# Linear attention: query projection with features on partitions instead of transposed rotated queries

### Which function is being tuned?

```python
def _lrpe(t, theta, offset=0):
    n = t.shape[-2]
    idx = (jnp.arange(n) + offset).reshape(1, -1, 1).astype(theta.dtype)
    ang = theta * idx
    return jnp.concatenate([t * jnp.cos(ang), t * jnp.sin(ang)], axis=-1)

q = jax.nn.silu(x @ Wq); k = jax.nn.silu(x @ Wk); v = x @ Wv
split = lambda t: t.reshape(b, n, h, hd).transpose(0, 2, 1, 3)   # 16 heads of 16
q, k, v = (split(q), split(k), split(v))
q = _lrpe(q, theta); k = _lrpe(k, theta)
energy = jnp.einsum('bhnd,bhmd->bhnm', q, k) * mask               # causal
out = jnp.einsum('bhnm,bhmd->bhnd', energy, v)
out = out.transpose(0, 2, 1, 3).reshape(b, n, d) @ Wo
out = out * jax.nn.sigmoid(x @ G1 @ G2)
out = (out - mu) / jnp.sqrt(var + EPS) * gamma + beta
```

### What was edited?

The query columns of the projection are now computed with features on partitions, from a copy `wq` of the weights with even and odd features regrouped; the keys keep tokens on partitions. After SiLU four DMAs copy the queries into `q2`, each feature onto an even and an odd partition, and VectorE multiplies `q2` by a table `by_dim` that has features on partitions, straight into `qT`. The four transposes of the queries and their ScalarE copy are gone. In VectorE's order the query multiplication moves from ahead of the state update to behind the product y and its statistics. In the expert stage VectorE transposes each table tile in 32x32 blocks and four DMAs store it as `by_dim`; gamma and beta are loaded later, since their memory is used for that.

```diff
@@ expert stage: the second table
+        def by_feature(dr, a):
+            return dr.rearrange("(r j) (c b i) -> b j c r i", r=4, c=4, i=BLOCK)[a]
 sync:
+                    for u in turn(h, 8):
+                        e.wait_ge(S["csT"], u + 1)
+                        for a in range(SPLIT):
+                            e.dma_start(by_feature(rows(by_dim, u), a), csT[BLOCK * a:BLOCK * a + BLOCK, :].rearrange(
+                                "j (c r i) -> j c r i", c=4, r=4)).then_inc(S["cTst"], 16)
 scalar:
-                e.activation(cs[:], red[:], ACT.Sin).then_inc(S["cs"], 1)
+                    e.wait_ge(S["csT"], u)
+                e.activation(cs[:].rearrange("p (n x) -> p x n", x=2), red[:], ACT.Sin).then_inc(S["cs"], 1)
 vector:
+            for u in turn(h, 9):
+                e.wait_ge(S["cs"], u + 1)
+                if u >= 1:
+                    e.wait_ge(S["cTst"], 16 * SPLIT * u)
+                e.transpose(csT[:], cs[:]).then_inc(S["csT"], 1)
@@ last stage, sync
+                for i in tile(s, 4, NT):
+                    e.wait_ge(S["qks"], i + 1)
+                    for y in range(2):
+                        for x in range(2):
+                            e.dma_start(B[i % 2]["q2"][x:P:2, :, y, :],
+                                        chunks(B[i % 2]["qks"][y:P:2, 0], KC)).then_inc(S[f"qd{i % 2}"], 16)
...
+                    e.dma_start(CQ[u % 2][:], rows(by_dim, u)).then_inc(S[f"cq{u % 2}"], 16)
@@ last stage, tensor
+                    for m in range(KC):
+                        for k in range(KC):
+                            e.matmul(bE[:, 0, m * P:(m + 1) * P],
+                                     wq[:, k, m * P:(m + 1) * P], d["xnT"][:, k, :], start=(k == 0),
+                                     stop=(k == KC - 1))
                     for k in range(KC):
-                        o = e.matmul(bE[:, 0], d["xnT"][:, k, :], wqk[:, k, :], start=(k == 0), stop=(k == KC - 1))
+                        o = e.matmul(bE[:, 0, C:2 * C], d["xnT"][:, k, :], wqk[:, k, C:2 * C], start=(k == 0),
+                                     stop=(k == KC - 1))
                     o.then_inc(S["qkp"], 1)
...
-                    for c in range(CH):
-                        o = e.transpose(bE[:, 2, c * P:(c + 1) * P], d["qr"][:, c * P:(c + 1) * P], ident)
-                    o.then_inc(S["tq"], 1)
-                    for u in pair(s, 11):
-                        carry_product(e, u)
-                    e.wait_ge(S["kr"], i + 1)
                     if i >= 1:
                         e.wait_ge(S["y"], i)
                     for c in range(CH):
                         o = e.transpose(bE[:, 3, c * P:(c + 1) * P], d["kr"][:, c * P:(c + 1) * P], ident)
                     o.then_inc(S["tk"], 1)
+                    for u in pair(s, 11):
+                        carry_product(e, u)
@@ last stage, vector
-        def rotated(e, i, x, n):
+        def rotated_keys(e, i):
...
+            e.tensor_tensor(d["kr"][:].rearrange("p (n x) -> p n x", x=2), bc(d["qks"][:, 1], 2, 2),
+                            CS[u % 2][:].rearrange("p (n x) -> p n x", x=2), ALU.mult).then_inc(S["kr"], 1)
+
+        def rotated_queries(e, i):
+            d, u = B[i % 2], i // 2
+            e.wait_ge(S[f"qd{i % 2}"], 64 * (i // 2 + 1))
+            e.wait_ge(S[f"cq{u % 2}"], 16 * (u // 2 + 1))
+            if i >= 2:
+                e.wait_ge(S["O"], i - 1)
+            e.tensor_tensor(d["qT"][:], d["q2"][:].rearrange("p m y n -> p (m y) n"), chunks(CQ[u % 2][:], CH),
+                            ALU.mult).then_inc(S["qT"], 1)
...
                 for i in tile(s, 4, NT):
-                    rotated(e, i, 0, "qr")
-                    rotated(e, i, 1, "kr")
+                    rotated_keys(e, i)
...
                     norm_stats(e, S, "1", i, d["ln1"], d["y"][:], 2)
+                for i in tile(s, 4, NT):
+                    rotated_queries(e, i)
                 for i in tile(s, 1, NT):
@@ last stage, scalar
-                e.copy(d["qT"][:], chunks(bE[:, 2], CH)).then_inc(S["qT"], 1)
...
+                    for k in range(KC):
+                        o = e.copy(wq[:, k].rearrange("p (m n y) -> p m n y", m=KC, y=2),
+                                   wqk[:, k, 0:C].rearrange("p (m y n) -> p m n y", m=KC, y=2))
+                    o.then_inc(S["wq"], 1)
```

More of the change, by code:

```diff
@@ L154, in build @@
     yg = dram("yg", [SLOTS * P, C], F32)
-    tables = dram("tables", [T // 2, 2 * C], F32)
+    tables, by_dim = dram("tables", [T // 2, 2 * C], F32), dram("by_dim", [T // 2, 2 * C], F32)
     with ExitStack() as keep:
@@ L203, in then_experts @@
             def then_experts(w2, xa, lead, hb, yb, mb, V):
-                return experts(nc, xn1, yg, w13, lane_w, w2, xa, lead, source, expert, W, stage, tables, K, T, C, KC,
+                return experts(nc, xn1, yg, w13, lane_w, w2, xa, lead, source, expert, W, stage, tables, by_dim, K, T, C, KC,
                                E, PAIRS, ONES, MIXED, F, later, wide, hb, yb, mb, V)
             def then_attention(X):
-                return attention_recurrence(nc, A, W, Sw, xn1T, x1, ysh, yg, weight, place, tables, K, T, C, KC, E * KC * 2 * F,
+                return attention_recurrence(nc, A, W, Sw, xn1T, x1, ysh, yg, weight, place, tables, by_dim, K, T, C, KC, E * KC * 2 * F,
                                             PAIRS + ONES, UNITS, MIXED, later, wide, X)
@@ L1009, in mixed_space, with experts @@
             "gT": chunks(b[:, 0:KF * P], KF), "xa": b[:, KF * P:KF * P + C]}
-def experts(nc, xn1, yg, w13, lane_w, w2, xa, lead, source, expert, W, stage, tables, K, T, C, KC, E, PAIRS, ONES, MIXED, F,
+def experts(nc, xn1, yg, w13, lane_w, w2, xa, lead, source, expert, W, stage, tables, by_dim, K, T, C, KC, E, PAIRS, ONES, MIXED, F,
             later, wide, hb, yb, mb, V):
@@ L1023, in experts @@
     S = semaphores(nc, "ex", "xT h si g y yo yst wa wb"
-                             " pos ang trnq trn hi mid lo ahead red cs cst"
+                             " pos ang trnq trn hi mid lo ahead red cs cst csT cTst"
                              " mpad mxa mxT mst mread mh0 mh1 msi0 msi1 mg0 mg1 mgTp mgTa mgTb my myo myst")
@@ L1043, in experts @@
         pos, ang = sb("pos", [P, TURNS]), sb("ang", [P, C])
-        trn, red, cs = (sb(n, [P, 2, C]) for n in ("trn", "red", "cs"))
+        trn, red = (sb(n, [P, 2, C]) for n in ("trn", "red"))
+        cs, csT = sb("cs", [P, 2 * C]), W["gamma_beta"][:].rearrange("p x c -> p (x c)")
         LEAD = ONES // 2
@@ L1121, in sync @@
                         e.wait_ge(S["myst"], 16 * MIXED)
+                        e.wait_ge(S["cTst"], 16 * SPLIT * TURNS)
                         wide.start(e)
@@ L1124, in sync @@
                         e.wait_ge(S["cs"], u + 1)
-                        e.dma_start(rows(tables, u), cs[:].rearrange("p x c -> p (x c)")).then_inc(S["cst"], 16)
+                        e.dma_start(rows(tables, u), cs[:]).then_inc(S["cst"], 16)
+                    for u in turn(h, 8):
[3 more added lines that the diff above has]
+                                "j (c r i) -> j c r i", c=4, r=4)).then_inc(S["cTst"], 16)
             if n1 == JOBS:
                 e.wait_ge(S["cst"], 16 * TURNS)
+                e.wait_ge(S["cTst"], 16 * SPLIT * TURNS)
         own = {}
@@ L1432, in attention_weights @@
         ("wqk", [P, KC, 2 * C]), ("wvg", [P, KC, 2 * C]), ("g2", [P, C]),
[L1433 to L1436, removed]
+        ("gamma_beta", [P, 2, C]), ("theta", [P, C]))}
+    W |= {n: W["gamma_beta"][:, x] for x, n in enumerate(("gamma", "beta"))}
+    return W, [(W["g2"][:], A["G2"]), (W["theta"][:], A["theta"].partition_broadcast(P))], (
+        [(W["wqk"][:], kcn(A["Wqk"])), (W["wvg"][:, :, 0:C], kcn(A["Wv"]))]
+        + [(W[n], A[n].partition_broadcast(P)) for n in ("gamma", "beta")])
 def recurrence_weights(sb, A, C, KC):
@@ L1484, in norm_apply, with attention_recurrence @@
     e.activation(dst, src, ACT.Identity, scale=ln.rs[:, 0:1], bias=ln.nm[:, 0:1]).then_inc(S[f"ap{tag}"], 1)
-def attention_recurrence(nc, A, W, Sw, xn1T, x1, ysh, yg, weight, place, tables, K, T, C, KC, ROOM, JOBS, UNITS, MIXED, later, wide, X):
+def attention_recurrence(nc, A, W, Sw, xn1T, x1, ysh, yg, weight, place, tables, by_dim, K, T, C, KC, ROOM, JOBS, UNITS, MIXED, later, wide, X):
     CH = 4
@@ L1499, in attention_recurrence @@
     out = A["out"]
-    dma = " ".join(f"{n}{L}" for n in ("xa", "ys", "cs", "out") for L in LANES)
+    dma = " ".join(f"{n}{L}" for n in ("xa", "ys", "cs", "cq", "qd", "out") for L in LANES)
     dma += " " + " ".join(f"a{k}{r}" for k in range(2) for r in range(4))
     ln = " ".join(f"{n}{t}" for n in ("mv", "rs", "ap") for t in ("0", "x", "1", "2", "3", "h"))
-    S = semaphores(nc, "la", f"{dma} {ln} zero hg hTp hT gp uc0 b0 bias y0 y1 x2 xnTp xnT qkp qks vgp v th gt qr kr"
-                             " tq tk qT kT en em0 em1 em2 em3 O oT U st z y ga xo wTp wT gfi nfi fi gc nc ig fc cc uo"
```

(52 more changed lines are left out.)

### What does the profiler show before the change?

One profiled execution on the slowest core, in us unless ns is written; L12 is line 12 of the kernel. 1 busy time (PEld: TensorE's weight loads), 2 busy tenths in 40 slices (PEclk: granted clock), 3 DMA queues, 4 the chain that ended last, 5 costly groups with the idle time before them and its releaser, 6 DMA issues.

```text
span 1368.3 us, 35590 instructions
## 1 busy us (share of the span) xinstructions
PE 1331.7 (97%) x12448; PEld 1117.9 (82%) x12448; DVE 947.3 (69%) x2351; ACT 672.4 (49%) x1820; POOL 769.8 (56%) x1278
## 2 busy tenths in 40 slices
PE   7999999999999999999999999989999999999996
PEld 6888888777987878787878789877888888888885
DVE  5888888486446665656565543467888888888865
ACT  4666666412533333333333333345566666666654
POOL 3566565315665545454545430746677777777534
PEclk9999999999999999999999999999999999999999
DMA  5444344263111111111111113541111212111000
GB/s 168 123 115 116 111 136 126 66 196 113 50 43 45 44 48 47 40 55 40 47 48 46 40 42 118 164 123 50 52 59 49 59 60 71 49 52 56 10 10 31
DMA packets 112014, 99.81 MB, mean 73 GB/s; under 512 B 17376, under 2 KB 101088, under 8 KB 111840
## 3 DMA queue, kind: packets, MB, share of 16 engines
q1 hardware_dynamic: 98944, 78.92, 18.8%
q0 software_dynamic: 11520, 17.06, 4.8%
q10 hardware_dynamic: 1376, 1.57, 0.3%
HBM read 63.68 MB, written 33.82 MB: 71 GB/s over the span
## 4 chain that ended last, share of the span: by engine, by line
PE 92%; DVE 3%; issue 2%; ACT 1%; POOL 1%; DMA 0%; DVEq 0%; POOLq 0%; ACTq 0%
PE wa_P L1281 11%; PE wa_Y L1293 6%; PE wa_qv L1281 6%; PE wa_Z L1293 5%; PE wa_xk L1281 5%; PE la_E L1783 4%; PE la_G L1656 3%; PE wa_Y L474 3%; PE la_E L1898 2%; PE wa_S L1174 2%; PE wa_xk L525 2%; PE wa_S L461 2%; PE wa_qv L534 2%; PE la_E L1788 2%; PE la_O L1656 2%; PE wa_qv L537 2%
## 5 line engine op out<-in xcount | busy, mean ns | idle before, releaser
L1083 POOL DMA_INDIRECT slot_xa<-xn,source x240 | 241.5, 1006 | 220.2 <-DVE lane_w L1250 99.0
L1281 PE MATMUL wa_P<-ex_xT,lane_w 128*128 128x256 f32 (+1 forms) x476 | 97.9, 358 | 0.1
L1281 PEld LDWEIGHTS wa_P<-ex_xT,lane_w 128*128 128x128 f32 x476 | 81.5, 191 | 12.7 <-issue 3.7
L2260 POOL DMA_INDIRECT la_a<-yg,place x64 | 65.3, 1020 | 37.0 <-issue 14.4
L1471 POOL TENSOR_SCALAR la_ln_ve<-la_ln_mv 128x1 f32<-128x1 f32 x128 | 30.0, 235 | 98.8 <-DVE la_ln_mv L1464 92.4
L1148 ACT COPY lane_w<-w 128x256 f32 x204 | 77.7, 383 | 10.3 <-issue 9.5
L1950 DVE TENSOR_TENSOR la_em<-la_E,consts 128x512 f32<-128x512 f32 x128 | 79.1, 679 | 4.2 <-PE la_E L1898 3.9
L1475 POOL TENSOR_TENSOR la_ln_rs<-la_ln_ve,consts 128x1 f32<-128x1 f32 x128 | 74.1, 579 | 10.7
L1148 DVE COPY lane_w<-w 128x256 f32 x204 | 59.3, 292 | 14.7 <-issue 13.7
L1165 DVE COPY stage<-w 128x768 f32 (+1 forms) x96 | 51.4, 535 | 23.2 <-issue 16.5
L1783 PE MATMUL la_E<-la_wqk,la_xnT 128*128 128x512 f32 x128 | 61.3, 601 | 1.2 <-DVE la_em L1950 0.7
(11 more groups left out here) (364 smaller groups left out, 3875.8 us busy)
## 6 DMA issues: line engine op xcount, KB each, us to landing
w<-in_w SPq DMA_DIRECT2D x32, 320.0 KB, 3.7
yg<-ex_yo SPq DMA_DIRECT2D x26, 256.0 KB
w<-in_w SPq DMA_DIRECT2D x16, 384.0 KB, 4.4
wa_xa<-in_x SPq DMA_DIRECT2D x32, 128.0 KB, 2.1
x<-wa_xo SPq DMA_DIRECT2D x32, 128.0 KB, 1.7
xn<-wa_xn SPq DMA_DIRECT2D x32, 128.0 KB, 1.8
xn1T<-wa_x1T SPq DMA_DIRECT2D x32, 128.0 KB, 2.2
tables<-ex_cs SPq DMA_DIRECT2D x16, 256.0 KB, 2.7
```

Of the source, the lines that this page charges most:

```text
L1083: e.indirect_dma_start(rows_in[:, a * KC * BLOCK:(a + 1) * KC * BLOCK], None, quarters, bass.IndirectOffsetOnAxis(ap=source[:, a, slot:slo ...
L1281: o = e.matmul(hb[m % len(hb)][:, x * w:(x + 1) * w], lanes[:, m % RING, k, x * P:(x + 1) * P], xT[n % 2][:, k, 0:w], start=(k == 0), stop ...
L2260: e.indirect_dma_start(YG[k][i % 4][:], None, yg, bass.IndirectOffsetOnAxis(ap=place[:, k, t:t + 1], axis=0)).then_inc(S[f"a{k}{i % 4}"], 16)
```

### How long did it take before?

| | us |
|---|---|
| median of 3 runs (1373.17 to 1376.29) | 1374.46 |
| the profiled execution, its own time | 1370.4 |
| its span | 1368.3 |
| TensorE (PE) busy | 1331.7 (97%) |
| VectorE (DVE) busy | 947.3 (69%) |
| ScalarE (ACT) busy | 672.4 (49%) |
| GpSimd (POOL) busy | 769.8 (56%) |

### What did the forecast say?

TensorE paces the stage, but VectorE's handover sets the end of steps with a rows product. Losses of 10.4 + 1.3 + 2.5 + 1 = 15 us, less 3 for slack, gave 1386 us, between 1375 and 1396.

### Faster or slower?

Run time went up by 1.0%.

| | before | after |
|---|---|---|
| median, us (4 runs each) | 1374.57 (1373.17 to 1376.29) | 1389.05 (1386.93 to 1390.63) |
| ratio, 95% interval | | 1.0104 (1.0086 to 1.0122) |
| the profiled execution, its own time | 1370.4 | 1386.9 |
| its span | 1368.3 | 1385.1 |
| TensorE busy | 1331.7 | 1325.0 |

The kernel became 1.0% slower. TensorE has 6.7 us less to do, and the chain that ended last, 92% TensorE and 3% VectorE before, is now 79% and 12%. The profiled execution of the kernel before was quicker than its four counted runs, so the two traces lie 16.8 us apart and the medians 14.5 us.

What follows compares the result with a forecast made beforehand.

Steps and rivals of the forecast that it cites:

- VectorE sets the end of a step with a rows product: Last stage, every second step: VectorE runs on to the last la_h addition, then la_em; TensorE's next projection waits for it.
- The handover that the forecast named: End of a step with a rows product: TensorE starts the next projection just after the first of four la_em products.
- such a step loses about 0.8 us: Steps with a rows product: 13 lose about 0.8 us each, 10.4 us, as TensorE's saving ends in a wait.
- the price of the product: Query multiplication on VectorE, 0.71 us mean, moved behind y into the stretch that ends with la_em.
- the steps without a rows product keep almost nothing, and lose 0.1 us: The 13 other steps: VectorE has about 0.6 us to spare; each loses about 0.1 us, 1.3 us in all.
- the early steps lose 0.5 us each: Five early steps: each loses about 0.5 us, 2.5 us in all.
- the expert stage costs 1 us: Expert stage: 16 more VectorE transposes and 64 more stores cost perhaps 1 us.
- 3 us are to be taken off for steps in which VectorE keeps slack: Discount of 3 us from the 15 us sum, for steps where VectorE keeps slack.
- the four DMAs a tile arrive in time: Query copies in each tile: the four DMAs start two thirds of a step earlier and should arrive in time.
- the split projection costs the same: Projection in 128-column and 256-column pieces: streams as many columns as now and should cost the same.
- VectorE's queue might absorb the product: Strongest opposing case: TensorE keeps 0.44 us in each of 32 tiles, 14 us, giving 1360 us; faster had chance 0.14.

### Why was the prediction right in its direction, and where it was off?

The main cause: the change moved a 0.70 us multiplication of the queries on VectorE from a place ahead of the state update, where VectorE often waited (14.9 us for TensorE between 900 and 1315 us, 35.8 us once the product was gone), to a place behind the gated product y, from which VectorE works almost without a gap until it hands over to TensorE with the first masking product. In the kernel before, one extra product of that size at that place and nothing else gave 1390.3 us, ratio 1.0117 (1.0078 to 1.0156); the whole change gave 1389.1 us, ratio 1.0104 (1.0086 to 1.0122). The steps with a rows product (every second step, in which VectorE has la_ucb and an addition to la_h more to do) grew from 14.07 to 15.38 us in both.

- That VectorE sets the end of a step with a rows product (predicted): shown. TensorE's waits for VectorE's la_em and la_ucb grew from 0.7 to 23.7 us between 900 and 1315 us. The handover that the forecast named, the first masking product la_em, has 9.9 us of them; the larger part, 13.8 us, are waits a little earlier, for la_ucb in the same stretch of VectorE. In these steps la_yn, which normalises y, began 2.20 us after y instead of 1.56 (medians). The Trainium skill, "TensorE: Matmul & The Clock Gate", section "Architectural detail: the array is 16× 32×32, not 1× 128×128", says of the queues that VectorE and ScalarE take their instructions strictly first in, first out; the trace agrees: la_yn, behind the product in the program's order, moved back by 0.64 us.
- That such a step loses about 0.8 us: too small. It lost 1.31 us at the median, and 12.5 us over 12 steps, where the forecast had 13 steps and 10.4 us. The term that was mis-sized is the price of the product, taken as little more than its own 0.71 us. In eight of the 12 steps the product also pushed la_yn wholly under two additions of GpSimd, which ran side by side with la_yn and la_yb before. la_yn and la_yb took 0.59 + 0.84 = 1.43 us before and 1.49 + 0.48 = 1.97 us after, 0.54 us more; 0.70 + 0.54 = 1.24 of the 1.31 us. With the additions moved to a later place on GpSimd, la_yn took 0.45 us and these steps 14.34 us. The Trainium skill, "SBUF — State Buffer", section "SBUF: two separate sides", says that a VectorE instruction with two SBUF inputs and a GpSimd instruction that reads SBUF exclude each other on a shared port, the later one waiting in full. The trace agrees that the later one waits: la_yn, with two SBUF tiles as inputs, took 0.45 us alone and 1.49 us when it came behind the first of two additions, which took 1.41 us together. Why it then waited for the second addition too, while in the kernel before the two engines took turns, is not shown.
- That the steps without a rows product keep almost nothing, and lose 0.1 us: nearly so; they lost 0.2 us at the median and 2.0 us over 13 steps. Without the query product they took 13.62 us instead of 14.01, so TensorE's saving was real and VectorE took it back: with the product they took 14.22 us.
- That the early steps lose 0.5 us each: the sum, 2.8 us for a predicted 2.5, came out by accident. Two of the five lost 0.57 and 0.74 us, two gained 0.77 and 0.05, and one lost 2.35. In that one TensorE ran at a low granted clock (0.58 over 4 us); the same step took 14.33 us instead of 12.64, also at a low clock, in the kernel before with the extra product ahead of the state update, where none of the other four lost more than 0.03 us.
- That the expert stage costs 1 us: no such cost shows. The first masking product started at 885.4, 885.5 and 885.8 us in the three profiled kernels with the new expert stage, and at 885.7, 886.2 and 888.2 us in the three with the old one.
- That 3 us are to be taken off for steps in which VectorE keeps slack: too much. Three of the 25 steps show such slack (two without a rows product took 13.62 us, one with it 13.81 instead of 13.86); at the forecast's own prices that is about 1.8 us.
- The total: from the first masking product to the last the trace lost 16.8 us, the medians of the runs differ by 14.5 us, and the forecast was 11.5 us. The mechanism was right and its price too small; that the time came within about 3 us of the forecast owes something to chance, as the early steps came out right by accident, and the 1 us for the expert stage, which does not show, made up for part of the price.
- That the four DMAs a tile arrive in time and the split projection costs the same: shown, to 0.04 us a step. VectorE stood idle for the DMAs twice, 0.8 us in all, and the projection took 1.83 us instead of 1.79. All that the change adds except the query product gave 1367.2 us beside 1371.9 us of the kernel before, ratio 0.9973 (0.9957 to 0.9989).
- That VectorE's queue might absorb the product, for a time of 1360 us: it did not, at that place. Ahead of the state update the same extra product cost 4.5 us (ratio 1.0034, 1.0019 to 1.0049), not 18, and of the 0.48 us that a step with a rows product lost there, 0.47 us are la_yn and la_yb growing beside GpSimd's additions, not the product itself.

### What carries over to other kernels?

Where two engines hand a step to each other, ask of a moved instruction which stretch it lands in: the waits that end on the receiving engine price it, not the busy shares (VectorE was 69% busy over the span). Look also at what the instructions behind it now run beside, since a shift of 0.7 us on VectorE cost another 0.5 us by a meeting with GpSimd. Work taken off the busiest engine pays only in the steps which that engine ends: with the transposes gone and no query product on VectorE, 0.39 us in a step without a rows product and nothing in a step with one.

### What did the runs show of the hardware?

The granted TensorE clock fell for a few microseconds near the end of the early steps in the profiled runs of the change and of the four kernels tried after it, but not in the profiled run of the kernel before; each kernel has one profile. Busy time by stretch (PE, PEld, DVE, ACT, POOL, then the granted clock as a share of full speed), changed kernel first, then the kernel before:

```profile
945.00:949.00 4.00, 4.00 (x16) 3.27 (x15) 0.92 (x4) 0.60 (x1) 2.60 (x6) 0.58 0.00 0
949.00:953.00 4.00, 4.00 (x99) 3.64 (x98) 1.54 (x6) 2.14 (x7) 1.18 (x2) 1.00 0.36 106
```

```profile
944.60:948.00 3.40, 3.40 (x31) 2.01 (x34) 1.19 (x5) 1.08 (x4) 2.22 (x5) 1.00 0.23 64
```

Right ahead of the fall TensorE ran 24 products of a single column, 2.6 us of them:

```profile
942.20 0.95 PE L1946 MATMUL la_H<-gw_c_start,gw_uf 128*128 128x1 f32 x8
943.01 1.03 PE L1946 MATMUL la_H<-gw_c_start,gw_ui 128*128 128x1 f32 x8
943.91 1.03 PE L1946 MATMUL la_H<-gw_c_start,gw_uc 128*128 128x1 f32 x8
```

A mean of 0.58 means most of that stretch at the lower level, 1.2 GHz. The projection then took 2.82 us to the values (944.80 to 947.62) instead of 1.79, and the step that holds it 14.99 us instead of 12.64. The kernel before runs the same 24 products and kept its clock in the profiled run; what made the difference was not tried. Such products are not needed for a fall: in the kernel before with the extra product behind y the granted clock fell twice more, to 0.63 from 897 to 901 us and to 0.57 from 1200 to 1204 us. TensorE had been busy for 1.70 of the 4 us ahead of the first and 2.47 of the 4 us ahead of the second, without a product of a single column there.
